# Order of the first attention normalisations and two TensorE waits at the start of the second attention, in a fused two-layer tower

## The diff under test

VectorE applies the attention norm of the second chunk (`d_apply(1)`) after the first tile's `normalise` and no longer before it. TensorE no longer waits for the last expert sums to be read ahead of the second tile's scores; the wait stands in the first `values_back`. Three `constants` matmuls stand in the old wait's place.

```diff
             def values_back(p):
                 pe.wait_ge(s["av_saved"], p + 1)
+                if p == 0:
+                    pe.wait_ge(s["y_read"], NC)
                 if p % 2 == 0 and p:
                     pe.wait_ge(s["comb_done"], p // 2)
...
             project_v(0)
             scores(0)
             fold_sums(3)
-            pe.wait_ge(s["y_read"], NC)
+            constants(bank[6][:, HB:2 * HB], 3)
             for t in range(T):
                 c, j = divmod(t, CH)
                 if t + 1 < T:
...
                 f1_apply(c)
-                if c:
-                    d_apply(c - 1)
+                if c == 1:
+                    d_apply(0)
             th = [P, CH, NH]
...
                 normalise(t)
                 if t == 0:
+                    d_apply(1)
                     add_experts(chunk[NC - 1])
                     f1_stats(NC - 1)
                 if t == 1:
```

## What the kernel has to compute

```python
    h = h + _L0_ffn_ref(_layernorm(h, axis=-1), ...)      # ends in out = _layer_norm(out + x, gamma, beta)
    h = h + _L1_attn_ref(_layernorm(h, axis=-1), ...)     # per sequence, 8 heads of width 8:
        patch_score = jax.nn.softmax(jnp.einsum('bhnd,bhmd->bhnm', q, k) * scale, axis=-1)
        attn = (1.0 - g) * patch_score + g * pos_score[None]
        out = jnp.einsum('bhnm,bhmd->bhnd', attn, v)
    h = h + _L1_ffn_ref(_layernorm(h, axis=-1), ...)
```

## The kernel as it stood

| | |
|---|---|
| median of 3 runs | 651.79 us (649.71 to 654.22) |
| the profiled execution's own time | 653.39 us |
| its span in the profile | 651.6 us, granted clock 0.964 |
| busy share of the span | PE 88%, PEld 67%, DVE 65%, ACT 54%, POOL 54% |
| chain that ended last, by engine | PE 60%, DVE 15%, ACT 9%, POOL 6% |

### Profiler output for the unedited kernel

One profiled execution on the slowest core, in us unless ns is written; L12 is line 12 of the kernel. 1 busy time (PEld: TensorE's weight loads), 2 busy tenths in 40 slices (PEclk: granted clock), 3 DMA queues, 4 the chain that ended last, 5 costly groups with the idle time before them and its releaser, 6 DMA issues.

```text
span 651.6 us, 12505 instructions
## 1 busy us (share of the span) xinstructions
PE 575.8 (88%) x4548; PEld 439.1 (67%) x4548; DVE 424.0 (65%) x1086; ACT 352.4 (54%) x917; POOL 353.2 (54%) x473
## 2 busy tenths in 40 slices
PE   6889999999899787678888878999999789999996
PEld 2647777778435565467777868886467577776686
DVE  3643664423766877798899879998326966666543
ACT  0066444442687764226688868750665456757430
POOL 1498653321620766879899889983556310000435
PEclk9999999999999987888999979999899799999999
DMA  7000000000000444200000000000000000000000
GB/s 259 21 0 3 1 2 1 1 0 2 1 1 2 64 75 74 75 1 2 2 0 2 1 2 1 2 1 0 2 1 2 1 2 1 2 2 2 1 17 16
DMA packets 10860, 10.43 MB, mean 16 GB/s; under 512 B 6000, under 2 KB 9840, under 8 KB 10544
## 3 DMA queue, kind: packets, MB, share of 16 engines
q1 hardware_dynamic: 7936, 7.48, 4.3%
q0 software_dynamic: 2144, 1.75, 1.7%
q10 hardware_dynamic: 720, 0.41, 0.3%
HBM read 5.77 MB, written 0.52 MB: 10 GB/s over the span
## 4 chain that ended last, share of the span: by engine, by line
PE 60%; DVE 15%; ACT 9%; POOL 6%; DMA 4%; issue 4%; SPq 1%; ACTq 0%; DVEq 0%; POOLq 0%
PE bank L1246 9%; PE bank L1234 8%; PE bank L1323 8%; PE bank L1525 5%; PE bank L1566 4%; DVE bank L2011 3%; DVE features L2005 2%; PE bank L1283 2%; PE bank L1624 2%; PE bank L1473 2%; PE bank L1314 2%; DMA coefs<-G 2%; PE bank L1293 2%; PE bank L1612 1%; DVE features L1981 1%
## 5 line engine op out<-in xcount | busy, mean ns | idle before, releaser
L1323 PE MATMUL bank<-ident,features 128*128 128x128 f32 x604 | 82.9, 290 | 10.9 <-DVE features L1981 6.2
L1323 PEld LDWEIGHTS bank<-ident,features 128*128 128x128 f32 x604 | 72.9, 151 | 18.1 <-DVE features L1981 11.9
L844 ACT ACTIVATE G<-bank,cols 128x512 f32<-128x512 f32 x64 | 43.3, 686 | 49.6 <-PE bank L1234 49.4
L1234 PE MATMUL bank<-xs,weights 128*128 128x512 f32 x128 | 59.9, 612 | 2.6 <-ACT xs L835 2.6
L588 POOL TENSOR_TENSOR features<-UV,coefs 128x1024 f32<-128x1024 f32 (+3 forms) x36 | 59.7, 1672 | 3.7 <-DVE UV L1968 3.7
L1246 PE MATMUL bank<-weights,G 128*128 128x128 f32 x512 | 59.8, 275 | 0.0
L1246 PEld LDWEIGHTS bank<-weights,G 128*128 128x128 f32 x512 | 58.4, 192 | 0.0
L1981 DVE TENSOR_TENSOR features<-UV,bank 128x1024 f32<-128x1024 f32 (+3 forms) x68 | 55.6, 861 | 2.2 <-PE bank L1323 1.3
L389 POOL TENSOR_SCALAR rstd<-mv 128x4 f32<-128x4 f32 x8 | 1.6, 194 | 96.2 <-DVE mv L401 96.2
L929 ACT ACTIVATE xs<-UV,coefs 128x32 f32<-128x32 f32 x232 | 50.4, 309 | 0.0
L929 ACT ACTIVATE sx<-UV,coefs 128x32 f32<-128x32 f32 x200 | 43.5, 308 | 0.0
(11 more groups left out here) (350 smaller groups left out, 1416.6 us busy)
## 6 DMA issues: line engine op xcount, KB each, us to landing
weights<-in_w SPq DMA_DIRECT2D x2, 1024.0 KB, 11.5
features<-in_tok SPq DMA_DIRECT2D x1, 768.0 KB, 6.3
weights<-in_ew SPq DMA_DIRECT2D x4, 128.0 KB, 3.1
weights<-in_ew SPq DMA_DIRECT2D x2, 256.0 KB, 3.0
coefs<-G POOLq DMA_DIRECT2D x16, 25.5 KB, 5.2
rows<-in_rows SPq DMA_DIRECT2D x1, 384.0 KB, 7.1
out_h<-H SPq DMA_DIRECT2D x3, 128.0 KB, 2.0
coefs<-G SPq DMA_DIRECT2D x14, 25.5 KB, 5.0
```

The source lines that it names most:

```text
L844: act.activation(G[:, 4 * (w % 2) + f, :], up_bank(f)[:], ACT.Gelu, bias=col("b1", 4 * i + f)).then_inc(s["tok_gelu"], 1)
L1234: mm(up_bank(f)[:], w1[:, i, P * f:P * f + P], xT[:, w % 2, :], start=True, stop=True).then_inc(s["tok_up"], 1)
L1323: last = mm(out[:, P * k:P * k + P], x[:, P * k:P * k + P], ident[:], is_transpose=True, start=first and k == 0, stop=last_ and k == n - 1 ...
```

## Expected

No engine alone was taken as the bound, but a chain through VectorE, ScalarE and TensorE. The second exponential's 2.6 us gain, carried to the end, gave 651.8 - 2.6 = 649.2 us, range 646.3 to 652.2.

## Measured

The kernel needs nearly the same time, 0.37% less.

The change made the kernel a little faster: the ratio of after to before is 0.9963, 95% interval 0.9945 to 0.998, from 20 runs of each. On the 651.8 us of before that is 2.4 us (1.3 to 3.6). The medians of those runs are 650.82 us (646.66 to 654.63) after and 654.26 us (649.71 to 657.71) before, 3.4 us apart, which is inside that interval. Executions of one kernel lie up to 8 us apart.

The account below looks back on a forecast made before the run.

Parts of the forecast that it names:

- a local saving carried unchanged to the end: From the second exponential on, ScalarE's queries and exponentials follow unbroken, so its 2.6 us gain reaches the kernel's end.
- The norm was said to be only moved: VectorE, second chunk's attention norm: same work as before, only moved, its result near 507.8 us.
- the second normalise 1.4 us earlier: VectorE, second tile: without waits of 0.34 and 1.11 us, the normalise ends about 1.4 us earlier, near 512.0.
- The turned input was said no longer to stand in front of the second exponential: ScalarE takes the turned input near 509 us; the second exponential starts near 512.1, not 514.68: 2.6 us gained.
- Everything behind was said to follow in unbroken order: ScalarE behind the second exponential: queries and exponentials follow in order, each released by the chain, carrying 2.6 us on.
- TensorE at the full clock: TensorE, second scores: expected at full clock, nearly gapless behind three constants, where they had run at 0.50.
- Moving the wait and adding the constants was taken as part of the gain: TensorE, second scores: needing only the first normalise, they start near 505.5 us, 3 us earlier, behind three constants.
- The rival, a half-clock stretch moved into the last experts: Last experts, TensorE-bound: twice a 4 us half-clock stretch costs some 5 us, near 654 us; no chance of its own.

## Afterwards

### Why the prediction's steps were wrong although its time came near

The forecast was 649.2 us, 2.6 us less than before, from a local saving carried unchanged to the end. The runs gave a ratio of 0.9963, 2.4 us less. The time came out near, but by luck: one step was 1.4 us too small, another left out 2.07 us that were given back, and the two nearly cancel (2.6 + 1.4 - 2.07 = 1.9 us, the local saving between the two profiles).

**The main cause.** The second chunk's attention norm stood ahead of the first tile's normalise on VectorE, and beside GpSimd's scale, shift and addition it took 2.36 us. Put behind the first normalise it is off that path and takes 1.11 us. With that move alone, the stretch from the addition of the third chunk's expert sums to the fifth tile's scores (the only part in which the change acts) fell to 21.85 and 21.94 us in its two profiles, from 24.56 and 24.24 us in two of the kernel before. With the move, the later wait and the constants together it is 22.7 us. With nothing moved, but GpSimd's three operations held back until the norm is done, it was 22.19 us: so most of the gain is that the norm no longer runs beside them, and the place behind the first normalise is one way to that. The timed runs bear this out only for the whole change; the move alone, at 1.0003 (0.9971 to 1.0035), could not be told from the kernel before, and the later wait and constants alone came out at 0.9965 (0.9936 to 0.9993). How the gain divides between the parts rests on the profiles.

**The norm was said to be only moved, its time unchanged, and the second normalise 1.4 us earlier.** Wrong. It came 2.69 us earlier (9.15 against 11.84 us into the stretch). The sum had the two waits that go, 0.34 us for the inverse root and 1.11 us for the second scores. The missing term is the norm itself, whose 2.36 us were carried to the new place: 2.36 - 1.11 = 1.25 us, and 0.34 + 1.11 + 1.25 = 2.70. That GpSimd was the reason is shown: with nothing else changed but GpSimd's three operations made to wait, the norm took 1.11 us in its old place. The Trainium skill, page SBUF — State Buffer, section "SBUF: two separate sides", says that VectorE, in a mode that takes two ports or with two inputs in SBUF, shares one pair of ports with GpSimd, held by whichever starts first for its whole instruction while the other blocks. The traces agree as far as they go: GpSimd's first operation began at 503.02 us, ahead of the norm at 503.14 us; its three operations took 0.63, 0.64 and 0.72 us beside the norm and 0.64, 0.63 and 0.72 us without it; the whole cost, 1.25 us, fell on VectorE. In which mode the norm ran, and how the later instructions of the two engines took turns, no run shows.

**The turned input was said no longer to stand in front of the second exponential, which would start 2.6 us earlier.** The mechanism was right, the size too small for the reason just given: the second exponential starts 3.98 us earlier, 2.69 from VectorE and 1.29 from ScalarE. Before, ScalarE was busy from 513.23 us with the turned input and the first turned scores until the exponential; now it has done both 0.78 us ahead of it.

**Everything behind was said to follow in unbroken order, with TensorE at the full clock, so that the saving reaches the end.** This is the step that failed the other way, and its sum had no term for it: 2.07 of the 3.98 us were given back within 6 us. VectorE's second normalise now leaves TensorE without work for 2.41 us ahead of the third scores; behind that the granted clock was 0.50, and the matmuls it hit, the first values (1.01 us), the second turned scores (1.90 against 1.09 us) and the query projection, are all waited for. I had looked only at the second scores, which did run at 1.00. Four matmuls whose results nobody reads, put into that gap, kept the clock at 1.00 and took 1.1 us off the stretch. The remaining 0.9 us I read from the timelines, without an experiment, as mostly TensorE's program order: third scores and first values stand ahead of the second turned scores, and the exponential no longer comes late enough for them to be hidden. With the gap filled the second turned scores start 1.69 us behind the start of the second exponential, in the kernel before 1.12 us: 0.57 us of it.

**Moving the wait and adding the constants was taken as part of the gain.** It is not, once the norm has moved. In the old order these two parts took 0.5 to 0.8 us off the stretch, 0.33 us of it by an earlier start of the second scores, the rest with a clock that fell later in that execution; with the norm moved, the change with them is 0.8 us slower in the stretch than without them. The second scores start 1.4 us earlier, the second normalise only 0.3 us, and TensorE's silence gathers ahead of the third scores. With that silence filled the stretch is 21.53 us, 0.3 us under the move alone, so the loss is the clock that falls there. The three constants are not to blame: without them the stretch is 22.71 us, with them 22.65 and 22.72.

**The rival, a half-clock stretch moved into the last experts, near 654 us.** It moved, but only onto the next tile: the clock fell about 13 us into the stretch, where it had fallen about 7.2 and 9.7 us into it in two executions of the kernel before. (Two stretches of 4 us at half clock would give up 4 us; the 5 us of this rival had 1 us too much.) From the fifth tile's normalise to the end it was 127.04 to 127.13 us in every profile, so the last experts were not touched.

**What stays open.** The gain of 1.5 to 1.9 us in the profiles lies inside the 1.3 to 3.6 us of the timed runs, but ten timed runs of the norm's move alone cannot tell it from the whole change: the stretch begins anywhere between 495.4 and 501.9 us. Why one execution of the norm's move alone kept the full clock over a silence of 2.79 us and the next did not is not explained by the kernel. The Trainium skill, page TensorE: Matmul & The Clock Gate, section "What's actually happening", says that the periods in which the gate judges TensorE's activity run free of the kernel, so that one kernel shows different amounts of slow matmuls from run to run; the two executions of the kernel before, with the fall about 7.2 and about 9.7 us into the stretch, agree.

### What to carry to other kernels

Before taking an instruction's time along to its new place, look at what runs beside it in the old one: here VectorE's four fp32 instructions from and to SBUF took 1.11 us alone and 2.36 us beside three GpSimd operations. When a chain gets shorter, follow TensorE's silences and not only its first matmul: the gap wanders to the next consumer, and the clock that falls behind it cost 0.09 us where VectorE had work in hand and 1.1 us where the chain waited. And judge a local edit by a stretch between two fixed instructions when the whole span scatters by more than the edit is worth.

### What the runs showed of the hardware that I had not expected

VectorE lost 1.25 us on four 128x128 fp32 tensor-by-scalar instructions beside three GpSimd tensor operations, GpSimd nothing. VectorE's reductions and subtractions that read from PSUM took 0.66 to 0.69 us each in both cases, whether that same GpSimd work ran beside them (after) or not. The norm of the third chunk, which met only the last of GpSimd's three operations (for the fourth chunk), took 1.53 to 1.55 us in every kernel.

The same kernel's clock fell at different points: about 7.2 us into the stretch, within TensorE's silence, and about 9.7 us, as the silence ended, in two executions of the kernel before. With the norm moved alone it did not fall in one execution and was low from about 9.8 to 13.2 us in the other.
